# Row sums, minima and norm moments kept apart by graph, late vectors loaded by broadcasting DMAs, and heads' rows of graphs 1 to 3 carried by DMA

## The chip, the cores and the metric

The kernel runs on one Trainium2 chip, on 8 cores that share nothing: each core takes 4 of the 32 graphs and loads all the weights for itself. The metric is the device time of the slowest core, in microseconds (us); smaller is better. Times of one kernel agree within a few tenths of a per cent from run to run.

## The reference, cut to what matters

Two graph layers with a norm ahead of each and a residual around each; `adj` is one 256 x 256 mask for all graphs.

```
h = relu(layernorm(x));  x = x + L0(h, adj)        # x: 32 graphs, 256 nodes, 256 features
h = relu(layernorm(x));  x = x + L1(h, adj)

L0: for each of 4 heads:  Wh = h W;  f1 = Wh a1, f2 = Wh a2
       e[n, m] = leaky(f1[n] + f2[m], 0.01);  p = softmax(mask(e));  head = elu(p Wh)
    out  = elu(attention of the same kind over the 4 heads side by side, with W_out and a_out)
    y    = relu(out w1 + b1) w2 + b2 + out;  L0 = layernorm(y) * gamma + beta
L1: one attention of that kind with W_last, a_last (leaky 0.2);  L1 = [p h | h]
```

## The kernel before, in words

Every core works through its 4 graphs, g = 0 to 3, but not one after the other: the steps of all graphs are woven together. The order is written out in tables, one for each engine (`TENSOR`, `SCALAR`, `VECTOR`, `GPSIMD`, `SYNC`): a line such as `"row h1": (16, 32, 50, 84)` gives the place of the step "row h1" in that engine's queue for graphs 0 to 3. Each engine runs its queue strictly in that order and waits on semaphores for what a step needs, so a step that waits holds up everything behind it on its engine. `PLACE` gives each step of TensorE one of the 8 PSUM banks, and a step waits until the bank's previous user has been read out.

The units are the four heads h0 to h3, "merge" (the second attention of L0) and "last" (the one of L1). For one unit and graph the chain of steps is: `row` (TensorE turns the column f2 into a row on all partitions, two 128 x 128 transposes per unit), `scores` (ScalarE: leaky(row + f1), twice 128 x 256), `mask_and_min` (VectorE, which leaves the row minimum in `row_min`), `exps` (ScalarE, which leaves the row sum in `row_sum`), `invert` (VectorE: `row_rec` = 1 / `row_sum`), `scale`, `turn` (TensorE transposes the weights), `turn_hi` and `turn_lo` (evictions), `attend` (products), then for a head `elu_exps`, `clip`, `elus`, `split_hi`, `split_lo`, and `merge` (products with W_out). Products of heads and merge are made three times with high and low parts for accuracy. f1 and f2 of graphs 1 to 3 come out of the products `values 2` and `values 5`, whose eviction `value_lo` also copies them into `fcol_heads`; the semaphore `fcol_kept` tells of that copy. f1 and f2 of graph 0 come from a product of its own, `fcol`.

At the end of each graph come the norm steps `stats`, `aggregate`, `var_eps` (VectorE), `rsqrt` (GpSimd) and the step that uses it (`norm_x`, `make_x1`, `norm_x1`), for the three norms x, y and x1. The last graph is cut into two halves of nodes, "m0" and "m1".

Before, the tiles `row_min`, `row_sum`, `row_rec`, `ln_stats`, `moments`, `var_eps` and `rstd` exist once and all graphs use the same cells, so three steps wait for the graph before:

```
def exps(g, n):      if g > 0: act.wait_ge(*inverted.whole(f"invert {n}", g - 1))
def invert(g, n):    if g > 0: ... result_left / scaled of graph g - 1
def stats(g, n):     if g > 0: ... rsqrt and the last use of the norm of graph g - 1
```

The vectors a_out, a_last, gamma, beta, b1 and b2 are loaded by six small DMAs of ScalarE's queue as rows of 128, turned by TensorE (`turn_b`), and four of them are spread over all partitions by ten more transposes (`spread_b 0` to `2`), evicted by ScalarE (`keep_b`).

Of the kernel before, what the change touches and what calls it, by code (L numbers as in the profile page):

```python
# [37 lines left out]
    "spread_a 1": (3,),  # L38
    "spread_a 0": (4,),
    "spread_a 2": (5,),  # L40
    "turn_x m1": (6, None, None, None),
    "spread_a 3": (7,),
# [3 lines left out]
    "turn_b": (11,),  # L46
    "whole 1 0": (12,),
    "fcol": (13, None, None, None),
    "turn_x": (None, 14, 28, 60),
    "spread_b 0": (15,),  # L50
    "row h1": (16, 32, 50, 84),
    "row h2": (17, 39, 54, 76),
    "row h3": (18, 31, 53, 78),
    "row h0": (19, 37, 57, 73),
    "whole 0 0": (20,),
    "values 5": (None, 21, 44, 66),
    "values 0": (None, 22, 41, 65),
    "values 1": (None, 23, 48, 83),
    "values 3": (None, 24, 40, 85),
    "turn h1": (25, 42, 62, 95),  # L60
    "values 2": (None, 26, 45, 68),
    "turn h2": (27, 51, 64, 90),
    "values 4": (None, 29, 43, 88),
    "attend h2": (30, 56, 70, 96),
    "turn h0": (33, 58, 72, 94),
    "attend h1": (34, 47, 69, 99),
    "turn h3": (35, 46, 74, 97),
    "attend h0": (36, 61, 80, 101),
    "attend h3": (38, 49, 82, 102),
    "spread_b 1": (52,),  # L70
    "merge 0": (55, 71, 89, 107),
    "merge 1": (59, 75, 87, 106),
    "row merge": (63, 79, 92, 110),
    "spread_b 2": (67,),
    "turn merge": (77, 93, 100, None),
    "attend merge": (81, 98, 104, None),
    "ffn_up": (86, 103, 108, None),
    "ffn_down": (91, 105, 111, None),
    "turn_x1": (109, 116, 128, None),
    "last_values 0": (112, 120, 131, 137),  # L80
    "last_values 1": (113, 119, 130, 138),
# [6 lines left out]
    "ffn_up m0": (None, None, None, 124),
    "ffn_up m1": (None, None, None, 125),
    "ffn_down m0": (None, None, None, 126),  # L90
    "ffn_down m1": (None, None, None, 127),
    "attend last": (129, 134, 141, None),
    "turn_x1 m0": (None, None, None, 135),
    "turn_x1 m1": (None, None, None, 136),
    "turn last m0": (None, None, None, 142),
    "turn last m1": (None, None, None, 143),
    "attend last m0": (None, None, None, 144),
    "attend last m1": (None, None, None, 145),
# [5 lines left out]
    "whole_x m0": (3, None, None, None),  # L104
    "w_hi 1 1": (4,),
    "whole_keep 0 1": (5,),
    "w_hi 1 0": (6,),
    "whole_keep 1 1": (7,),
    "whole_keep 1 0": (8,),
    "o_hi 2": (9,),  # L110
    "x_hi": (None, 10, 29, 71),
    "keep_b 0": (11,),
    "scores h1": (12, 30, 56, 109),
    "scores h2": (13, 42, 59, 102),
    "scores h0": (14, 39, 77, 108),
    "exps h1": (15, 33, 66, 111),
    "exps h2": (16, 50, 68, 113),
    "scores h3": (17, 37, 62, 96),
    "value_hi 1": (None, 18, 54, 120),
    "value_hi 5": (None, 19, 52, 84),  # L120
    "exps h3": (20, 43, 81, 110),
    "turn_hi h1": (21, 44, 78, 124),
    "exps h0": (22, 61, 83, 114),
    "turn_hi h2": (23, 60, 80, 118),
    "value_hi 2": (None, 24, 51, 85),
    "whole_keep 0 0": (25,),
    "value_hi 4": (None, 26, 47, 116),
    "scale h0": (27, 63, None, 121),
    "value_hi 0": (None, 28, 45, 98),
    "value_hi 3": (None, 31, 64, 106),  # L130
    "turn_hi h0": (32, 67, 92, 126),
    "turn_hi h3": (34, 49, 91, 131),
    "elu_exps h2": (35, 69, 88, 127),
    "scale h1": (None, 36, None, None),
    "clip h2": (38, 73, 90, 128),
    "elu_exps h0": (40, 74, 99, 136),
    "elu_exps h1": (41, 58, 87, 132),
    "scale h3": (None, 46, 89, 117),
    "elu_exps h3": (48, 65, 104, 137),
    "scale h2": (None, 53, None, None),  # L140
    "clip h3": (55, None, 105, 138),
    "split_hi h0": (57, None, 103, 142),
    "merge_keep 1": (70, 94, 112, 147),
    "merge_keep 0": (72, 93, 119, 146),
    "keep_b 1": (75,),
    "clip h0": (None, 76, None, None),
    "scores merge": (79, 97, 122, 149),
    "exps merge": (82, 100, 125, 151),
    "keep_b 2": (86,),
    "turn_hi merge": (95, 123, 134, None),  # L150
    "elu_exps merge": (101, 130, 144, None),
    "split_hi h3": (None, None, 107, 143),
    "ffn_relu": (115, 139, 148, None),
# [155 lines left out]
    "w_lo 0 0": (3,),  # L309
    "w_lo 1 1": (4,),  # L310
    "w_lo 1 0": (5,),
    "rsqrt x": (None, 6, 8, 10),
    "o_lo 1": (7,),
    "o_hi 0": (9,),
    "o_hi 3": (11,),
# [1468 lines left out]
```

## Time and profile before

| What | Value |
|---|---|
| Time of 3 runs, median (lowest to highest) | 147.55 us (147.36 to 148.08) |
| Time of the profiled execution | 147.94 us |
| Span of its slowest core, first to last instruction | 146.2 us |
| Spans of its 8 cores | 144.1 to 146.2 us |
| Busy: TensorE, VectorE, ScalarE, GpSimd | 136.1, 118.9, 110.5, 30.2 us |
| HBM read and written by one core | 4.08 MB, 1.05 MB |

Each engine is a queue of its own, and the end is set by whichever chain of waits comes last. A busy share is an average over stages with different limits, so it is read together with the waits of one stage. PE is TensorE, DVE VectorE, ACT ScalarE, POOL GpSimd, SP the engine that issues DMAs.

### The profile page before, as it was taken

To read this page: it belongs to the slowest core of one execution; us is meant where nothing else is said; L and a number is where in the kernel's file an instruction comes from. 1 tells how busy PE (TensorE), PEld (TensorE's weight loads), DVE (VectorE), ACT (ScalarE), POOL (GpSimd) and SP (SyncE) were. 2 spreads that over 40 slices of the span, in tenths; PEclk is the share of its full clock that TensorE was granted. 3 is DMA by queue.
4 is the path that set the end of the run, shared out by engine and by line. 5 is a ranking of instruction groups with operands and counts; after the bars stand their busy time and mean duration, and the time that the engine had idled before them with its cause. 6 is when DMAs were issued, how large, how long until landed. Compare 5 with 4: busy or idle time off the path is not lost.

```text
span 146.2 us, 3049 instructions; the slowest of 8 cores (144.1 to 146.2 us)
## 1 busy us (share of the span) xinstructions
PE 136.1 (93%) x904; PEld 122.8 (84%) x904; DVE 118.9 (81%) x431; ACT 110.5 (76%) x301; POOL 30.2 (21%) x39
## 2 busy tenths in 40 slices
PE   5899899999998999999999999999999999938972
PEld 4863879988897999999999999999899989836742
DVE  0598999989999999799889988669988499774541
ACT  0464699999987998997599998999904899525580
POOL 1377404000784100700000000010160131140010
PEclk9999999999999999999999999999999999995598
DMA  4899700000000000000000000000000000000214
GB/s 99 223 296 272 224 10 0 0 2 2 0 4 0 0 0 4 0 2 0 4 2 0 0 4 0 0 0 2 0 4 2 0 0 0 4 0 0 101 48 140
DMA packets 3963, 5.31 MB, mean 36 GB/s; under 512 B 334, under 2 KB 2412, under 8 KB 3948
## 3 DMA queue, kind: packets, MB, share of 16 engines
q1 hardware_dynamic: 3888, 5.11, 11.9%
q8 instruction: 7, 0.11, 0.3%
q14 instruction: 8, 0.07, 0.2%
q10 hardware_dynamic: 60, 0.02, 0.0%
HBM read 4.08 MB, written 1.05 MB: 35 GB/s over the span
## 4 chain that ended last, share of the span: by engine, by line
PE 71%; DVE 10%; ACT 7%; issue 5%; DMA 4%; DVEq 0%; POOL 0%; SPq 0%; ACTq 0%
PE ps L1506 35%; PE ps L1581 7%; PE ps L1702 5%; PE ps L1609 5%; PE ps L1723 4%; DMA work<-in_L_gnn_W_heads 4%; DVE x L1173 3%; PE ps L1562 3%; PE ps L1746 3%; PE ps L1602 2%; ACT work L980 2%; ACT work L971 2%; PE ps L1621 1%; PE ps L1647 1%; ACT probsT_last L918 1%
## 5 line engine op out<-in xcount | busy, mean ns | idle before, releaser
L1299 DVE CUSTOM_DVE_ANT_0 work<-work,mask_first 128x256 f32<-128x256 f32 x40 | 16.7, 458 | 3.4 <-ACT work L971 3.3
L1506 PE MATMUL ps<-Wo_lo,cat_hi 128*128 128x258 f32 x64 | 18.7, 293 | 0.0
L1506 PE MATMUL ps<-Wo_hi,cat_lo 128*128 128x258 f32 x64 | 18.1, 283 | 0.0
L1506 PE MATMUL ps<-Wo_hi,cat_hi 128*128 128x258 f32 x64 | 18.0, 282 | 0.0
L1581 PE MATMUL ps<-ident,work 128*128 128x128 f32 x96 | 15.2, 281 | 2.8 <-ACT work L980 2.7
L980 ACT ACTIVATE work<-work,row_min_h 128x256 f32<-128x256 f32 x32 | 16.4, 541 | 0.0
L1581 PEld LDWEIGHTS ps<-ident,work 128*128 128x128 f32 x96 | 11.2, 143 | 4.5 <-issue 3.0
L1506 PE MATMUL ps<-probsT_lo,val_hi 128*128 128x256 f32 x48 | 14.3, 299 | 0.0
L1343 DVE SCALAR_TENSOR_TENSOR work<-work,ps 128x512 f32<-128x512 f32 (+1 forms) x21 | 13.5, 652 | 0.6 <-ACT work L1020 0.5
L971 ACT ACTIVATE work<-ps,fcol_heads 128x256 f32<-128x256 f32 x32 | 13.4, 497 | 0.2 <-PE ps L1581 0.2
L1506 PE MATMUL ps<-probsT_hi,val_lo 128*128 128x256 f32 x48 | 13.5, 281 | 0.0
L1506 PE MATMUL ps<-probsT_hi,val_hi 128*128 128x256 f32 x48 | 13.5, 281 | 0.0
L880 POOL TENSOR_TENSOR rstd_x<-var_eps_x,half_neg 128x2 f32<-128x2 f32 (+1 forms) x10 | 6.9, 689 | 30.9 <-DVE var_eps_x L1290 30.9
L880 POOL TENSOR_TENSOR rstd_y<-var_eps_y,half_neg 128x2 f32<-128x2 f32 (+1 forms) x5 | 3.3, 656 | 45.8 <-DVE var_eps_y L1290 45.8
L1506 PE MATMUL ps<-Wv_lo,hT_hi 128*128 128x344 f32 x36 | 12.7, 352 | 0.1
L1014 ACT ACTIVATE work<-ps 128x512 f32<-128x512 f32 (+1 forms) x21 | 12.2, 601 | 0.3 <-PE ps L1609 0.2
L1506 PEld LDWEIGHTS ps<-Wo_lo,cat_hi 128*128 128x128 f32 x64 | 12.1, 189 | 0.1
L1506 PEld LDWEIGHTS ps<-Wo_hi,cat_lo 128*128 128x128 f32 x64 | 12.1, 189 | 0.1
L1506 PEld LDWEIGHTS ps<-Wo_hi,cat_hi 128*128 128x128 f32 x64 | 12.1, 189 | 0.0
L1506 PE MATMUL ps<-Wv_hi,hT_hi 128*128 128x344 f32 x36 | 11.5, 320 | 0.0
L1506 PE MATMUL ps<-Wv_hi,hT_lo 128*128 128x344 f32 x36 | 11.5, 319 | 0.0
L850 POOL TENSOR_TENSOR cat_lo<-work,cat_hi 128x512 fp32r<-128x512 f32 x5 | 6.8, 1362 | 20.6 <-DVE cat_hi L1351 13.7
(134 smaller groups left out, 395.5 us busy)
## 6 DMA issues: line engine op xcount, KB each, us to landing
x_in<-in_x SPq DMA_DIRECT2D x4, 256.0 KB, 8.3
work<-in_L_gnn_W_heads SPq DMA_DIRECT2D x2, 512.0 KB, 6.7
work<-in_L_gnn_W_out SPq DMA_DIRECT2D x3, 256.0 KB, 8.3
out<-x SPq DMA_DIRECT2D x3, 256.0 KB, 2.1
adj_sb<-in_adj SPq DMA_DIRECT2D x1, 256.0 KB, 8.7
x<-in_L_gnn_W_out SPq DMA_DIRECT2D x1, 256.0 KB, 10.3
Wu<-in_L_gnn_w SPq DMA_DIRECT2D x1, 256.0 KB, 9.3
Wd<-in_L_gnn_w SPq DMA_DIRECT2D x1, 256.0 KB, 9.3
```

Source lines behind the costliest of these rows:

```text
L850: nc.gpsimd.tensor_tensor(lo, src, hi.bitcast(F32), ALU.subtract).then_inc(finished.on["pool"], 1)
L880: nc.gpsimd.tensor_tensor(rstd[n][:, at], var_eps[n][:, at], half_neg[:, at], ALU.pow).then_inc(ln_rstd.on["pool"], 1)
L971: nc.scalar.activation(probs[n][:, m, :], src, ACT.Prelu, bias=col[:, m, u.head:u.head + 1], alpha=u.slope).then_inc(scored.on["act"], 1)
L980: nc.scalar.activation(probs[n][:, m, :], probs[n][:, m, :], ACT.Exp, scale=-1.0, bias=row_min[n][:, m:m + 1], accum_out=row_sum[n][:, m:m ...
L1014: nc.scalar.activation(elu_from(n)[:, :, nodes(m)], attended_in(n, g, m), ACT.Exp).then_inc(elu_exp.on["act"], 1)
L1299: nc.vector.tensor_tensor_reduce(probs[n][:, m, :], probs[n][:, m, :], mask[:, m, :], -1.0, 3e38, ALU.add, ALU.min, row_min[n][:, m:m + 1] ...
L1343: nc.vector.scalar_tensor_tensor(out=part, in0=part, scalar=-1.0 if by_act else 1.0, in1=attended_in(n, g, m), op0=ALU.mult, op1=ALU.max). ...
L1506: ins = nc.tensor.matmul(out_ap, l, r, start=first and i == 0, stop=final and i == 2)
L1581: last = nc.tensor.transpose(to, probs[n][:, at, j * P:(j + 1) * P], ident[:])
L1609: last = nc.tensor.matmul(to[:, k, :], merge_vals[g % 2][:, j, k * P:(k + 1) * P], probsT_one[n][:, j, nodes(m)], start=j == 0, stop=j == ...
L1702: last = nc.tensor.matmul(to[:, d, :], Wu[:, k, d * P:(d + 1) * P], elu_from("merge")[:, k, nodes(m)], start=k == 0 and d == 0, stop=k == ...
L1723: last = nc.tensor.matmul(to[at], ff[:, k, nodes(at)], Wd[:, k, :], start=False, stop=k == K - 1, skip_group_check=True)
```

## The change

Three edits, and a new order of all steps with them.

**Cells by graph.** The seven tiles get a dimension for the graph, and the three waits above are gone.

**Late vectors.** a_out, a_last, gamma and beta are loaded by SP straight into all 128 partitions by DMAs whose source repeats (0.26 MB and three times 0.13 MB); b1 and b2 are loaded as columns, 256 elements of 4 bytes each. `turn_b`, `spread_b`, `keep_late` and `keep_b` are gone, and with them eleven transposes.

**Heads' rows.** `BY_DMA` was empty and is now (1, 2, 3): for graphs 1 to 3 the step `row` of the four heads is gone, 24 transposes in all. Instead SP writes f2 of the four heads from `fcol_heads` to DRAM in two DMAs (`rows_out`: 128 x 4 elements each, which land 4 bytes apart by 256 elements), waits for both, and reads each head's row back into all partitions with a DMA (`spread`, 128 x 1 KB). `scores` of those graphs reads this tile in SBUF instead of a PSUM bank, and waits for that DMA.

```
-BY_DMA = ()
+BY_DMA = (1, 2, 3,)
...
-    "row h1": (16, 32, 50, 84),
+    "row h1": (16, None, None, None),
...
+    "rows_out": (None, 0, 5, 10),
+    "spread 3": (None, 1, 8, 13),
...
-        row_sum = {n: sb(f"row_sum_{n}", [P, M]) for n in NAMES}
+        row_sum = {n: sb(f"row_sum_{n}", [P, NB, M]) for n in NAMES}
...
+            def spread_late(name, vector, done):
+                load(late_vector(name), vector.to_broadcast([P, LATE[name]]), done)
+
+            spread_late("a_out", a_out.rearrange("(a d) -> a d", a=1), loaded_a_out)
             for dst, w in ((Wu[:], w1), (Wd[:], w2), (Wl[:, :, 0:O1], W_last)):
                 load(dst, w.rearrange("(k p) o -> p k o", p=P), loaded_ffn)
+            spread_late("a_last", a_last.rearrange("s o a -> a (s o)"), loaded_late)
+            for name, vector in (("gamma", gamma), ("beta", beta)):
+                spread_late(name, vector.rearrange("(a d) -> a d", a=1), loaded_late)
+            for dst, vector in ((b1_col, b1), (b2_col, b2)):
+                sp.dma_start(dst[:], vector.rearrange("(k p) -> p k", p=P), allow_slow_non_contiguous=True).then_inc(loaded_late, 16)
...
-                for reached in rows_kept.all("rows_keep", g):
-                    sp.wait_ge(*reached)
-                sp.dma_start(rows_outside[g % 2], head_rows[g % 2][:]).then_inc(rows_stored[g % 2], 16)
+                sp.wait_ge(fcol_kept, max(fcol_at[name, g] for name in WITH_FOLDS))
+                for m in range(M):
+                    sp.dma_start(rows_outside[g % 2, :, nodes(m)].rearrange("h p -> p h"), fcol_heads[g % 2][:, m, H:2 * H],
+                                 allow_slow_non_contiguous=True).then_inc(rows_stored[g % 2], 16)
...
             def exps(g, n):
 
-                if g > 0:
-                    act.wait_ge(*inverted.whole(f"invert {n}", g - 1))
...
             def invert(g, n, m=None):
 
-                if g > 0:
-                    for reached in result_left.all("last_result", g - 1) if n == "last" else scaled.all(f"scale {n}", g - 1):
-                        dve.wait_ge(*reached)
```

**The order of SP's queue.** After the weights and the late vectors SP now has this for graphs 1 and 2 (`fcol_heads1` is graph 1's tile, `head_spread1` holds the four rows read back; x4 are the four heads):

```order
L784 DMA x_in3<-in_x 128x512
L820 DMA rows_outside<-fcol_heads1 128x4x1 [waits fcol_kept]
L820 DMA rows_outside<-fcol_heads1 128x4x1
L828 DMA head_spread1<-rows_outside 128x256 [waits rows_stored1] x4
L820 DMA rows_outside<-fcol_heads0 128x4x1 [waits fcol_kept]
L820 DMA rows_outside<-fcol_heads0 128x4x1
L828 DMA head_spread0<-rows_outside 128x256 [waits rows_stored0] x4
```

Before, SP had nothing to do between its last load and the first store of a result; now graph 1's rows wait for `fcol_kept` there.

**ScalarE ahead of graph 1's first scores.** Before, the stretch ahead of them reads so (`row_rec_h0` belongs to `scale h0`, `val1_hi` to `value_hi` of graph 1, `hT0_hi` to `x_hi` of graph 2, and the last row but one is graph 1's first `scores`):

```order
L918 ACTIVATE val1_hi<-ps 128x336
L918 ACTIVATE val_whole<-ps 128x512
L918 ACTIVATE val1_hi<-ps 128x344
L987 ACTIVATE work<-work,row_rec_h0 128x256 x2
L918 ACTIVATE val1_hi<-ps 128x344
L918 ACTIVATE hT0_hi<-ps 128x512
L971 ACTIVATE work<-ps,fcol_heads1 128x256 x2
L918 ACTIVATE val1_hi<-ps 128x344
```

Now, behind both evictions that `fcol_kept` needs (`value_hi 5` and `value_hi 2`) and one `exps`, it reads so, and the last row is graph 1's first `scores`:

```order
L953 ACTIVATE work<-ps,fcol_heads0 128x256 x2
L960 ACTIVATE work,row_sum_h2<-work,row_min_h2 128x256 x2
L967 ACTIVATE work<-work,row_rec_h1 128x256 x2
L913 ACTIVATE val1_hi<-ps 128x344
L913 ACTIVATE probsT_merge<-ps 128x512
L967 ACTIVATE work<-work,row_rec_h2 128x256 x2
L913 ACTIVATE val_whole<-ps 128x512
L960 ACTIVATE work,row_sum_h0<-work,row_min_h0 128x256 x2
L913 ACTIVATE val1_hi<-ps 128x344
L913 ACTIVATE probsT_last<-ps 128x512
L913 ACTIVATE hT0_hi<-ps 128x512
L953 ACTIVATE work<-head_spread1,fcol_heads1 128x256 x2
```

The two evictions of graph 1's scores columns moved ahead of most of graph 0's softmax, and the scores' source is `head_spread1` in place of a bank.

**VectorE near the end.** Before, the last norm of graph 3 (its two halves are the rows `x1n1<-x1_3`) has the masks of graph 2's last attention between its halves (`row_rec_last` in the first row is `invert last` of graph 0):

```order
L1309 RECIPROCAL row_rec_last<-row_sum_last 128x2
L1290 TENSOR_SCALAR var_eps_x1<-moments_x1 128x1
L1429 TENSOR_SCALAR x1n1<-x1_3,moments_x1,rstd_x1 128x256
L1299 ISA work,row_min_last<-work,mask_last 128x256
L1299 ISA row_min_last 128x1
L1299 ISA work,row_min_last<-work,mask_last 128x256
L1299 ISA row_min_last 128x1
L1429 TENSOR_SCALAR x1n1<-x1_3,moments_x1,rstd_x1 128x256
L1477 SCALAR_TENSOR_TENSOR x1_0<-ps,row_rec_last,x1_0 128x128 x2
```

Now the result of graph 0 (`x1_0<-ps`) stands between the halves, and the masks behind them:

```order
L1255 RECIPROCAL row_rec_last<-row_sum_last 128x2
L1239 TENSOR_SCALAR var_eps_x1<-moments_x1 128x1
L1375 TENSOR_SCALAR x1n1<-x1_3,moments_x1,rstd_x1 128x256
L1423 SCALAR_TENSOR_TENSOR x1_0<-ps,row_rec_last,x1_0 128x128 x2
L1375 TENSOR_SCALAR x1n1<-x1_3,moments_x1,rstd_x1 128x256
L1248 ISA work,row_min_last<-work,mask_last 128x256
```

The first row is the one that `exps last` of graph 1 waited for before, since both graphs wrote one `row_sum_last`; it waits for it no more.

## Rows read from the trace of the kernel before

**Rows 1.** The page: the span of the slowest core.

```profile
span 146.2 us, 3049 instructions; the slowest of 8 cores (144.1 to 146.2 us)
```

**Rows 2.** Busy time of each engine by stretch (us, count), granted TensorE clock, DMA.

```profile
20.00:120.00 100.00, 99.45 (x712) 94.15 (x711) 89.65 (x305) 86.77 (x237) 17.78 (x18) 1.00 0.01 1
131.40:138.30 6.90, 6.29 (x27) 5.21 (x28) 3.25 (x14) 3.62 (x13) 0.10 (x1) 0.51 0.10 38
```

**Rows 3.** The chain that ended last, in time: start, length, work.

```profile
17.20 0.87 PE ps L1562 x8
```

**Rows 4.** Timeline of ScalarE, two stretches: start, length, line, operation.

```profile
17.50 0.59 ACT L918 ACTIVATE late<-ps 128x512 f32<-128x512 f32 x1
...
30.36 0.46 ACT L918 ACTIVATE val_hi<-ps 128x344 fp32r<-128x344 f32 x1
30.69 0.61 ACT L918 ACTIVATE probsT_last<-ps 128x512 f32<-128x512 f32 x1
31.17 0.53 ACT L980 ACTIVATE work<-work,row_min_h 128x256 f32<-128x256 f32 x1
...
32.16 0.61 ACT L918 ACTIVATE probsT_merge<-ps 128x512 f32<-128x512 f32 x1
...
33.11 0.94 ACT L987 ACTIVATE work<-work,row_rec_h 128x256 f32<-128x256 f32 x2
33.91 0.87 ACT L971 ACTIVATE work<-ps,fcol_heads 128x256 f32<-128x256 f32 x2
34.63 0.68 ACT L1020 ACTIVATE work<-work 128x512 f32<-128x512 f32 x1
```

**Rows 5.** Timeline of VectorE around graph 1's features and values.

```profile
17.64 0.69 DVE L1363 SCALAR_TENSOR_TENSOR hT_lo<-ps,hT_hi 128x512 fp32r<-128x512 f32 x1
18.24 0.42 DVE L1173 CUSTOM_DVE_ANT_0 x<-work,late 128x256 f32<-128x256 f32 x1
...
27.00 0.14 DVE L1375 COPY fcol_heads<-ps 128x8 f32<-128x8 f32 x1
...
27.48 0.15 DVE L1375 COPY fcol_heads<-ps 128x8 f32<-128x8 f32 x1
```

**Rows 6.** Timeline of VectorE, then of GpSimd, at 41 us.

```profile
40.71 0.41 DVE L1299 CUSTOM_DVE_ANT_0 work<-work,mask_first 128x256 f32<-128x256 f32 x1
...
41.05 1.51 DVE L1299 CUSTOM_DVE_ANT_0 work<-work,mask_first 128x256 f32<-128x256 f32 x1
...
40.87 1.41 POOL L850 TENSOR_TENSOR cat_lo<-work,cat_hi 128x512 fp32r<-128x512 f32 x1 [1.23 <-DVE cat_hi L1351]
```

**Rows 7.** DMAs: SP's queue, a store (KB each, us to landing), SP's timeline.

```profile
q1 hardware_dynamic: 3888, 5.11, 11.9%
...
out<-x SPq DMA_DIRECT2D x2, 128.0 KB, 1.7
...
4.21 1.92 SPq L799 DMA_DIRECT2D work<-in_L_gnn_W_out  x3
```

**Rows 8.** Timelines near the end: TensorE, ScalarE, VectorE, GpSimd; in brackets idle before.

```profile
128.04 1.06 PE L1746 MATMUL ps<-Wl,h1T 128*128 128x130 f32 x8
131.37 1.09 PE L1581 MATMUL ps<-ident,work 128*128 128x128 f32 x4 [2.27 <-ACT work L980]
...
136.40 2.07 PE L1746 MATMUL ps<-Wl,h1T 128*128 128x130 f32 x8 [0.20 <-ACT h1T L918]
...
139.02 0.41 PE L1562 MATMUL ps<-ident,last_vals 128*128 128x128 f32 x2
...
130.62 0.51 ACT L980 ACTIVATE work<-work,row_min_last 128x256 f32<-128x256 f32 x1 [2.90 <-DVE row_rec_last L1309]
...
133.56 0.42 DVE L1299 CUSTOM_DVE_ANT_0 work<-work,mask_last 128x256 f32<-128x256 f32 x1 [2.46 <-ACT work L971]
...
134.27 0.41 DVE L1429 TENSOR_SCALAR x1n<-x,moments_x,rstd_x 128x256 f32<-128x256 f32 x1
...
130.81 0.70 POOL L880 TENSOR_TENSOR rstd_x<-var_eps_x,half_neg 128x1 f32<-128x1 f32 x1 [0.42 <-DVE var_eps_x L1290]
```

More of the change, by code:

```diff
@@ L88 @@
[L88 to L98, printed above, removed]
+    "whole 0 0": (11,),
@@ L147 @@
[L147 to L153, printed above, removed]
-    "scale merge": (None, None, 129, None),
-    "clip h1": (None, None, None, 133),
-    "add_b2": (None, 135, 145, None),
-    "split_hi h2": (None, None, None, 140),
-    "split_hi h1": (None, None, None, 141),
-    "x1_keep": (150, 157, 170, None),
@@ new lines @@
+    "scores h3": (11, 29, 60, 116),
+    "scores h2": (12, 41, 70, 94),
+    "scores h1": (13, 31, 61, 92),
+    "exps h3": (14, 43, 78, 119),
+    "value_hi 5": (None, 15, 44, 76),
+    "value_hi 2": (None, 16, 42, 72),
+    "exps h1": (17, 35, 68, 98),
+    "scores h0": (18, 36, 58, 95),
+    "exps h2": (19, 51, 83, 103),
+    "scale h1": (20, None, 77, 107),
+    "value_hi 0": (None, 21, 55, 85),
+    "turn_hi h3": (22, 52, 96, 130),
+    "scale h2": (23, 57, None, None),
+    "whole_keep 1 0": (24,),
@@ L399 @@
-    "turn last m1": (None, None, None, 0),
-    "attend last m0": (None, None, None, 2),
-    "attend last m1": (None, None, None, 0),
+    "whole 0 1": (4,),
+    "whole 1 1": (1,),
+    "whole 0 0": (5,),
+    "fcol": (2, None, None, None),
+    "turn_x": (None, 5, 1, 1),
+    "row h3": (2, None, None, None),
+    "row h0": (1, None, None, None),
+    "row h1": (3, None, None, None),
+    "row h2": (0, None, None, None),
+    "values 5": (None, 5, 6, 6),
+    "values 2": (None, 2, 2, 1),
+    "whole 1 0": (3,),
@@ new lines @@
+    "attend merge": (5, 2, 3, None),
+    "ffn_up": (5, 2, 6, None),
+    "ffn_down": (5, 6, 5, None),
+    "turn_x1": (7, 7, 5, None),
+    "last_values 0": (7, 3, 5, 7),
+    "last_values 1": (3, 7, 7, 6),
+    "turn merge m0": (None, None, None, 6),
+    "row last": (3, 2, 7, 6),
+    "turn merge m1": (None, None, None, 2),
+    "attend merge m0": (None, None, None, 6),
+    "attend merge m1": (None, None, None, 2),
+    "ffn_up m0": (None, None, None, 6),
+    "turn last": (5, 2, 5, None),
@@ L931, in o_hi @@
                 hi_copy(out_columns(Wo[0], i), raw_out_rows(i), out_hi)
-            def keep_b(i):
-                first, width = SPREADS[i]
-                act.wait_ge(*late_spread.whole(f"spread_b {i}", 0))
-                hi_copy(late[:, first * P:(first + width) * P], bank(f"spread_b {i}", 0)[:, 0:width * P], late_ready)
             def whole_x(g, m):
@@ L1532, in spread_a @@
                 spread(a_cols, 4 * h, 4, bank(f"spread_a {h}", 0), a_spread)
-            def spread_b(i):
-                freed(pe, f"spread_b {i}", 0)
-                pe.wait_ge(*late_kept.whole("keep_late", 0))
-                spread(late_cols, *SPREADS[i], bank(f"spread_b {i}", 0), late_spread)
-            def rows(g):
-                freed(pe, "rows", g)
-                pe.wait_ge(fcol_kept, max(fcol_at[name, g] for name in WITH_FOLDS))
-                for m in range(M):
-                    last = nc.tensor.transpose(bank("rows", g)[0:H, m * P:(m + 1) * P], fcol_heads[g % 2][:, m, H:2 * H], ident[:])
-                last.then_inc(rows_made.on["pe"], 1)
             def row(g, n):
@@ L1750, in _ @@
             pe.wait_ge(constants_made, CONSTANTS)
-            steps = {"turn_a": turn_a, "turn_b": turn_b, "spread_a": spread_a, "spread_b": spread_b, "rows": rows, "row": row, "turn": turn,
+            steps = {"turn_a": turn_a, "spread_a": spread_a, "row": row, "turn": turn,
                      "attend": attend, "turn_x": turn_x, "whole": whole, "fcol": fcol, "values": values, "merge": merge,
```

697 lines of the change are left out of this document (318 added, 379 removed).

## Prediction

> **What bounds the kernel now.** I read the windows by stage first, then the chain that ended last, then the timelines of the places where the chain leaves TensorE. The windows show two different kernels. From 20 to 120 us TensorE is busy for 99.45 of 100 us, VectorE for 89.65 and ScalarE for 86.77 [rows 2]: there TensorE sets the pace, but the other two have only 10 to 13 us of slack over the whole stretch, so work taken off TensorE is worth its length only while they keep up. From about 131 us to the end it is a chain of small steps between engines, at a granted clock of 0.51 for 7 us [rows 2], the lower of the two levels.
>
> In that tail the reader should see one knot. `exps last` of graph 1 on ScalarE started at 130.62 after 2.90 us of idle, and what ended the idle was the reciprocal of graph 0's row sums on VectorE. TensorE waited 2.27 us for these exps, and behind that turn it had the row from which ScalarE makes graph 2's last scores. VectorE waited 2.46 us for those scores, and the second half of graph 3's norm stood behind this wait: it ran at 134.27, though GpSimd had its reciprocal root ready at 131.51 [rows 8]. So a wait for a shared cell of graph 0 travelled over three engines to the last graph. While it lasted TensorE idled, and behind it the clock was at the lower level: the eight products with Wl that took 1.06 us at 128.04 took 2.07 at 136.40 [rows 8].
>
> **The change part by part.** *TensorE loses transposes.* Eight of them take 0.87 us on the chain, 0.109 each [rows 3]. Graphs 1 to 3 lose 24, the late vectors ten that stand in busy stretches: 34 x 0.109 = 3.7 us. The eleventh, `turn_b`, stands just ahead of a wait for the head folds and counts nothing.
>
> *ScalarE.* A `scores` pair from a bank paces at 0.72 us (33.91 to 34.63), a `scale` pair, whose source is SBUF, at 0.80 (33.11 to 33.91) [rows 4]. `scores` of the heads now reads SBUF: 12 pairs x 0.08 = 1.0 us more. The three `keep_b` go; the first took 0.59 as profiled [rows 4], the second has its size and the third half of it, so about 1.2 us less. Net nothing. VectorE loses one small eviction.
>
> *The rows' way over DRAM.* It must be shorter than the time that the order leaves between `fcol_kept` and the first `scores` of graph 1. I work out that time from rows. Without `keep_b 0`, ScalarE can start graph 0's scores at 17.50, where `keep_b 0` stood [rows 4]. Three pairs of scores (0.72 each), one `exps` (31.17 to 32.16, 0.99) and two value evictions (0.33 each) bring it to 21.3. From there to graph 1's scores it has three `exps`, one scores pair, two `scale` (0.80), two value evictions and four copies of 128 x 512 (0.48) [rows 4]: 7.9 us, so it arrives at 29.2. VectorE starts `x_lo` at about 17.6 and takes 0.60; then come three mask pairs and a fold of the same kind (a half paces at 0.34), one value eviction with its copy (0.48, 27.00 to 27.48) and the last copy [rows 5, 6]: `fcol_kept` comes at 21.7. That leaves 7.5 us, and I take 7.0, since waits between engines will delay the copy more than the scores. For graphs 2 and 3 the same sum over the new order leaves about 8.5 us.
>
> The way itself: the trace of before has no DMA with 4-byte pieces, so I bound it. Issue: three loads of 256 pieces cost SP 1.92 us, 0.64 each [rows 7]; a `rows_out` has 512 pieces, a `spread` 128 pieces, so by count 1.28 and 0.32, and two `rows_out` cost 0.6 (if count doesn't matter) to 2.6. Packets: queue 1 used 11.9% of 16 engines' 146.2 us for 3888 packets [rows 1, 7], 0.072 us for one of 1.3 KB on average; the 1024 pieces of 4 bytes are 64 per engine, so nothing to 4.6 us. Landing: 1.7 us for a 128 KB store [rows 7], counted once for the write and once for the read. From below 0.6 + 1.7 + 0.3 + 1.7 = 4.3, from above 2.6 + 4.6 + 1.7 + 0.3 + 1.7 = 10.9. The pieces carry 1/300 of such a packet's bytes, so I take a third of its price, and the issue half hidden behind the packets: 1.3 + 1.5 + 1.7 + 0.3 + 1.7 = 6.5 us. That fits into 7.0, with little to spare; each us beyond would be ScalarE idle, since it is otherwise full there. The other three heads' rows follow 0.3 us apart, and their scores are further apart than that.
>
> The Trainium skill's page "DMA: Bandwidth & Descriptors" speaks against this edit: its section "Rules for kernel authors" says that a strided last dimension becomes one descriptor per element and should be rearranged, and that a plain DMA with a rearranged pattern is the wrong way to transpose. No row of before shows such a transfer. The page's fixed 2.0 us per DMA (section "Anatomy of one DMA"), twice, would make 4.0 us plus the issue, an estimate inside my bounds.
>
> *The late loads.* They add 0.64 MB to the queue. By queue 1's own bytes and time [rows 1, 7], a_out's 0.26 MB cost 0.26 / 5.11 x 0.119 x 146.2 = 0.9 us. W_out, the load ahead of it, had landed when the fold at 18.24 read it [rows 5]; so a_out is there by 19.1. The first fold that reads it now stands behind two mask pairs, not before 19.6. The others are first read tens of us later. I cost them at nothing; if a_out came late, VectorE would wait with graph 1's masks behind it, us for us.
>
> *GpSimd moved.* VectorE's half mask at 41.05 took 1.51 us instead of 0.41 while GpSimd ran a low part of 1.41 [rows 6]. In the new order GpSimd's high and low parts of W_out stand at 16 to 23 us, beside graph 0's masks, where nothing can fill TensorE; I charge one such collision, 1.1 us. TensorE's gain thus is 3.7 - 1.1 = 2.6 us.
>
> *The tail.* From 131.51 (the root) to 139.02 (graph 3's last row) before took 7.5 us [rows 8]. In the new order the half norm stands behind graph 0's result alone. Then: result 0.6, half norm 0.41, its turn and eviction 0.4 each, the products 1.06 at the higher clock, their eviction 0.3, and 0.3 for handoffs, 3.5 us in all. Where a row of [rows 8] has no such step, 0.3 and 0.4 are estimates from copies and transposes of its size. Gain 4.0. What follows the row, about 7 us to the end of the span, I leave as it is: the clock may well fall there, as it did before behind an idle TensorE.
>
> **Sum.** 2.6 + 4.0 = 6.6 us. The profiled execution took 147.94 us, span 146.2 [rows 1]; it stands 0.4 above the median of 147.55. 147.94 - 6.6 = 141.3, against the median 140.9; I say 141.2.
>
> **The rivals.** *TensorE's relief goes nowhere.* If VectorE and ScalarE, with 10 to 13 us of slack in 100 but in the wrong places, become the pace in 20 to 70 us, or if the clock falls earlier in a tail that now begins earlier, only the tail's 4.0 is left: 143.5. For it: both were over 86% busy. Against: their total work stays the same. *The rows come late.* At a way of 9.5 us ScalarE stalls 2.5 + 1.0 + 1.0 in the three graphs: 141.2 + 4.5 = 145.7. For it: every piece is 4 bytes, the page's rule above. Against: it needs a packet price near that of full ones. *Slower than before.* The same way over DRAM, past the point where the three stalls eat both gains: 3 x way - 24 = 6.4 + 0.7, so from 10.4 us on; at the upper bound of 10.9 it would be 141.2 + 8.7 = 149.9. For it: the bound is worked out from real packets. Against: two bounds must be met at once, and ScalarE's idle time later in the graphs would take some of it back. *The tail doesn't change.* If graph 1's exps, freed from graph 0's reciprocal, meet another wait of the same length (their masks, or the products ahead in TensorE's queue), and the transposes are absorbed: 147.5.
>
> **How the numbers follow.** The forecast gets 0.60, with a range of its own of 139 to 143; relief nowhere 0.17; rows late 0.11; slower 0.06; tail unchanged 0.06. Half a per cent is what a measurement of this kernel can tell from no change. Faster takes the first three, less 0.01 of the third's upper end, 0.87; slower takes its case and that 0.01, 0.07; same 0.06. The lower end is without collision and with a tail of 3 us, 147.5 - 3.7 - 4.5 = 139.3, and 0.8 less for the case that ScalarE's 1.2 us from `keep_b` count early on while the scores' 1.0 are hidden later: 138.5; the upper end of 146.0 reaches over the middle of the late rows. Left out are the last two cases and the ends of the others, just under 0.2.
>
> **What would show it.** In the profile after: no idle of ScalarE ahead of graph 1's first scores (a stall there names the DMA `head_spread`); landing of `rows_out` and `spread` together near 6.5 us; TensorE gap-free from about 20 us, with graph 3's merges done 2 to 4 us earlier; no wait of `exps last` for a reciprocal of the graph before; the second half norm within 1 us of its root; the row of graph 3 about 3.5 us behind that root. Wrong it would be made by stalls on `head_spread` in all three graphs, by VectorE stretched by GpSimd at 17 to 23 us for more than a collision, or by a low clock over the whole tail.

## The result and the profile after

| Kernel | Time of 4 executions, median (lowest to highest) | Ratio to before, 95% interval |
|---|---|---|
| before | 147.81 us (147.36 to 148.08) | |
| with the change | 196.84 us (193.88 to 198.39) | 1.318 (1.306 to 1.331) |

The forecast was 141.2 us with a range of 138.5 to 146.0. Its sign was wrong, and it missed the time by 55.6 us: the change is almost a third slower.

In some executions of every kernel, and in all executions of some, two to eight of the cores had a lower granted clock (0.76 to 0.83) than the others and took 3 to 19 us longer, so below I compare executions without it where there are any, and else cores without it, the undisturbed ones (rows of the change are from core 0).

The first view is the list of waits of the kernel with the change (engine, line, what it waited for: us in total, how often, the longest).

```profile
ACT work L953 <- DMA head_spread<-rows_outside: 45.2, 3, 16.7
...
SPq L828 <- DMA rows_outside<-fcol_heads: 33.7, 2, 17.1
```

ScalarE waited three times, once a graph, for rows that came back from DRAM: 45.2 us of this core's span of 189.8. Before that SP itself stood up to 17.1 us between the write and the read, until the semaphore told that the write had landed (below: until it was acknowledged). The chain that ended last shows the same six pieces in time (start, length, what):

```profile
24.32 17.10 DMA rows_outside<-fcol_heads
41.44 3.95 DMA head_spread<-rows_outside
...
58.19 17.65 DMA rows_outside<-fcol_heads
75.86 5.78 DMA head_spread<-rows_outside
...
96.71 16.91 issue
113.68 4.88 DMA head_spread<-rows_outside
```

The write is the long half on this core (the third one, 95.79 to 113.68, stands there as "issue"). Not on all: in nine of the 24 cases of core and graph (on cores 1, 3, 5 and 7) the write was acknowledged after 8.7 to 10.7 us, and then the read took 12.5 to 15.8 us more. From the first issue of the write to the first scores it was 19.5 to 24.6 us in every case. And the DMA engines do next to nothing while the write lasts; these are windows of the same core (busy us and count of TensorE, its loads, VectorE, ScalarE, GpSimd; then clock, DMA share, GB/s):

```profile
20.00:120.00 100.00, 56.62 (x354) 52.64 (x354) 48.59 (x179) 50.76 (x142) 11.40 (x10) 0.79 0.12 23
...
59.20:75.50 16.30, 7.71 (x62) 7.09 (x60) 6.73 (x19) 5.55 (x15) 2.37 (x2) 0.87 0.03 1
```

In 59 to 75 us the 16 engines were busy for 3% of the time. So it is not the packets on these engines that take long but what lies between them and the acknowledgement. Against [rows 2], TensorE fell from 99.45 busy us in 20 to 120 us to 56.62, and its clock from 1.00 to 0.79. Behind a stall the clock was still low: from the first scores of graph 1 to the next stall core 0 took 19.6 us at a clock of 0.86, where core 0 of the run without the way (e5) took 18.4 at 1.00. Over the whole span its work beside the stalls took 4 us more than there (144.6 and 140.6); that all of this is the clock is likely, but no run tested it.

ScalarE ahead of graph 1's first scores, and VectorE's two copies that `fcol_kept` tells of ([rows 4, 5] before):

```profile
30.69 0.68 ACT L913 ACTIVATE hT_hi<-ps 128x512 fp32r<-128x512 f32 x1
45.50 0.91 ACT L953 ACTIVATE work<-head_spread,fcol_heads 128x256 f32<-128x256 f32 x2 [14.13 <-DMA head_spread<-rows_outside]
...
23.17 0.17 DVE L1321 COPY fcol_heads<-ps 128x8 f32<-128x8 f32 x1
23.74 0.14 DVE L1321 COPY fcol_heads<-ps 128x8 f32<-128x8 f32 x1
```

ScalarE came at 31.4 and the columns were there at 23.9: the time that the order leaves is 7.5 us. The way from there to the scores took 21.6.

The tail (GpSimd's last reciprocal root, VectorE's second half norm, TensorE's products and graph 3's row; [rows 8] before):

```profile
179.05 0.70 POOL L875 TENSOR_TENSOR rstd_x<-var_eps_x,half_neg 128x1 f32<-128x1 f32 x1 [0.32 <-DVE var_eps_x L1239]
...
179.85 0.41 DVE L1375 TENSOR_SCALAR x1n<-x,moments_x,rstd_x 128x256 f32<-128x256 f32 x1
...
180.95 1.23 PE L1671 MATMUL ps<-Wl,h1T 128*128 128x130 f32 x8
182.72 0.40 PE L1487 MATMUL ps<-ident,last_vals 128*128 128x128 f32 x2
```

From the end of the root to the row it took 3.0 us instead of 7.5: this part did what was forecast, under 45 us of stalls.

### The profile page after: what moved, and what is told of

The parts are those of the page before. It is cut to its first block, busy times and chain, and to the rows that moved or that the text cites. A ratio compares the mean times of both kernels' runs of the same rounds, so it can differ in the third digit from the quotient of the medians.

```text
span 195.8 us, 2934 instructions; the slowest of 8 cores (188.4 to 195.8 us)
## 1 busy us (share of the span) xinstructions
PE 149.8 (77%) x869; PEld 135.7 (69%) x869; DVE 117.9 (60%) x430; ACT 111.7 (57%) x297; POOL 31.0 (16%) x40
## 4 chain that ended last, share of the span: by engine, by line
PE 50%; DMA 34%; DVE 6%; ACT 4%; issue 2%; SPq 1%; POOL 0%; DVEq 0%; ACTq 0%; POOLq 0%
DMA rows_outside<-fcol_heads 23%; PE ps L1452 21%; DMA head_spread<-rows_outside 12%; PE ps L1648 4%; PE ps L1627 4%; PE ps L1506 4%; PE ps L1546 3%; PE ps L1534 3%; DVE x L1135 3%; ACT work L953 2%; PE ps L1671 2%; PE ps L1527 2%; PE ps L1446 1%; PE ps L1660 1%; PE ps L1642 1%
## 5 line engine op out<-in xcount | busy, mean ns | idle before, releaser
L1506 PE MATMUL ps<-ident,work 128*128 128x128 f32 x96 | 17.0, 310 | 26.8 <-ACT probsT_merge L913 13.7
L1248 DVE CUSTOM_DVE_ANT_0 work<-work,mask_first 128x256 f32<-128x256 f32 x40 | 15.8, 429 | 33.8 <-ACT work L953 33.8
L953 ACT ACTIVATE work<-head_spread,fcol_heads 128x256 f32<-128x256 f32 x24 | 10.6, 500 | 43.4 <-DMA head_spread<-rows_outside 43.4
L1452 PE MATMUL ps<-Wo_lo,cat_hi 128*128 128x258 f32 x64 | 21.3, 333 | 12.0 <-ACT merge_vals L913 12.0
L1452 PEld LDWEIGHTS ps<-Wo_lo,cat_hi 128*128 128x128 f32 x64 | 15.1, 235 | 12.4 <-ACT merge_vals L913 12.3
L1452 PE MATMUL ps<-Wo_hi,cat_lo 128*128 128x258 f32 x64 | 20.5, 320 | 0.0
L1452 PE MATMUL ps<-Wo_hi,cat_hi 128*128 128x258 f32 x64 | 20.4, 319 | 0.0
L1101 DVE TENSOR_TENSOR probsT_lo<-ps,probsT_hi 128x512 fp32r<-128x512 f32 x12 | 8.1, 683 | 17.3 <-ACT probsT_hi L913 17.1
L1452 PE MATMUL ps<-probsT_lo,val_hi 128*128 128x256 f32 x48 | 16.4, 342 | 0.0
L1452 PEld LDWEIGHTS ps<-Wo_hi,cat_lo 128*128 128x128 f32 x64 | 15.1, 236 | 0.0
L1452 PE MATMUL ps<-probsT_hi,val_hi 128*128 128x256 f32 x48 | 15.1, 314 | 0.0
L1452 PE MATMUL ps<-probsT_hi,val_lo 128*128 128x256 f32 x48 | 15.1, 314 | 0.0
L1452 PEld LDWEIGHTS ps<-Wo_hi,cat_hi 128*128 128x128 f32 x64 | 15.0, 235 | 0.0
L1452 PE MATMUL ps<-Wv_hi,hT_lo 128*128 128x344 f32 x36 | 12.5, 347 | 0.0
L1452 PE MATMUL ps<-Wv_hi,hT_hi 128*128 128x344 f32 x36 | 12.5, 347 | 0.0
```

Of the source, the lines that this page charges most:

```text
L953: nc.scalar.activation(probs[n][:, m, :], src, ACT.Prelu, bias=col[:, m, u.head:u.head + 1], alpha=u.slope).then_inc(scored.on["act"], 1)
L1101: nc.vector.tensor_tensor(lo, src, hi.bitcast(F32), ALU.subtract).then_inc(finished, 1)
L1248: nc.vector.tensor_tensor_reduce(probs[n][:, m, :], probs[n][:, m, :], mask[:, m, :], -1.0, 3e38, ALU.add, ALU.min, row_min[n][:, g, m:m + ...
L1452: ins = nc.tensor.matmul(out_ap, l, r, start=first and i == 0, stop=final and i == 2)
L1506: last = nc.tensor.transpose(to, probs[n][:, at, j * P:(j + 1) * P], ident[:])
```

## Experiments

Theory A: the way over DRAM is the whole loss, and the other edits gain what was forecast; within it, A1: DRAM takes the small pieces one by one. The rivals are named in the expectations. All kernels run beside the kernel before on the same chip.

**No way at all (e1, and again as e5).** `rows_out` and `spread` go, `scores` reads gamma.

```
-    src = head_spread[g % 2][:, u.head, :]
+    act.wait_ge(loaded_late, 16 * LATE_LOADS)
+    src = late_vector("gamma")
```

> The changed kernel without the heads' rows' way over DRAM: no rows_out and no spread; the scores of graphs 1 to 3 read the gamma vector, which lies in SBUF early, in place of f2's row (so the rows' values are left out; all instructions of the engines stay). Theory A (the way over DRAM is the whole loss, the other edits gain what was forecast): 139 to 143.5 us, no idle of ScalarE over 2 us ahead of any scores. Rival C (the new order or the late vectors lose time by themselves, the way only part of it): 146 us or more, with another long wait in its trace.

> The first kernel without the way (gamma in place of the rows, whose values are left out) once more, beside the next three. Theory A: by the four cores that showed the full clock in its first run (spans of 137.7 to 139.1 us), a time of 139.5 to 141 us against 147.6 for the kernel before. Rival C: 146 us or more.

The undisturbed cores of the profiled e1:

```profile
core 4: 139.1 us, clock 0.988
core 5: 138.4 us, clock 1.000
core 6: 138.4 us, clock 1.000
core 7: 137.7 us, clock 1.000
```

In e5 the six undisturbed cores gave 138.2 to 141.0, where the kernel before has 144.1 to 146.2 [rows 1]. About 2 us lie around the span and the slowest core counts, so an execution of only such cores would take 141 to 143 us, an estimate: inside the expectation of e1, up to 2 us above that of e5, and far from rival C. Without the way the forecast of 141.2 would have been right in sign and inside its range, but up to 2 us too low. Core 5's tail in e1, the same rows as above:

```profile
127.62 0.70 POOL L870 TENSOR_TENSOR rstd_x<-var_eps_x,half_neg 128x1 f32<-128x1 f32 x1 [0.33 <-DVE var_eps_x L1234]
...
128.41 0.41 DVE L1370 TENSOR_SCALAR x1n<-x,moments_x,rstd_x 128x256 f32<-128x256 f32 x1
...
131.29 0.40 PE L1482 MATMUL ps<-ident,last_vals 128*128 128x128 f32 x2
```

**The read alone (e4).** `rows_out` goes, `spread` reads four rows of x.

```
-    sp.dma_start(head_spread[g % 2][:, h, :], rows_outside[g % 2, h:h + 1, :].to_broadcast([P, N]))
+    sp.dma_start(head_spread[g % 2][:, h, :], x[g, h:h + 1, :].to_broadcast([P, N]))
```

> Only the reading half of the way: the four spreads of a graph read rows of the input x in DRAM (so the rows' values are left out), issued by SP at the same place, and nothing is written ahead of them. Theory A1 (the write is the slow half, the slow reads were queued behind writes not yet finished): 1.75 us of issue and 2 to 4 us to landing, hidden: within 2 us of the run without a way, 139 to 145 us. Rival B (the repeated read is slow by itself): the reads of graph 1 take over 10 us again, ScalarE idles 3 us or more ahead of its scores, 146 us or more.

Its executions took 158.27 to 159.47 us; their undisturbed cores had spans of 137.6 to 140.7, like those of e1 and e5 (137.0 to 141.0). The trace shows no idle time ahead of a graph's first scores on any core, and the reads landed in 3.2 us (the median of the slowest core):

```profile
head_spread<-in_x SPq DMA_DIRECT2D x12, 128.0 KB, 3.2
```

So a source in DRAM that is read 128 times isn't slow by itself; rival B falls.

**By SBUF instead of DRAM (e3).**

```
-    sp.dma_start(rows_outside[g % 2, :, nodes(m)].rearrange("h p -> p h"), fcol_heads[g % 2][:, m, H:2 * H], ...)
+    for h in range(H):
+        sp.dma_start(rows_inside[g % 2][h:h + 1, nodes(m)], fcol_heads[g % 2][:, m, H + h:H + h + 1])
```

> The rows are written to four partitions of an SBUF tile instead of DRAM, still in 1024 pieces of 4 bytes a graph (eight transfers of 128 pieces, since a transfer goes to one partition), and spread from there to all partitions. Theory A1 (it is DRAM that is slow with the small writes): way about 3 us issue, 2 us landing, 0.4 us issue, 2 to 4 us landing, 8 to 9 us in all; ScalarE idles at most 2 us a graph, 141 to 148 us. Rival A3 (pieces of 4 bytes cost the DMA engines their time wherever they land): the way stays over 15 us, 165 us or more.

204.2 to 206.4 us; the four undisturbed cores of the profiled one took 195.9 to 199.8. A1's time was missed, and A3's number came true without its cause, since the two halves of the way changed places. The DMAs (KB each, us to landing):

```profile
head_spread<-rows_inside SPq DMA_DIRECT2D x12, 128.0 KB, 13.7
...
rows_inside<-fcol_heads SPq DMA_DIRECT2D x24, 0.5 KB, 2.0
```

A transfer of 128 pieces of 4 bytes landed in 2.0 us at the median, and SP issued the read 6.5 to 8.3 us after the first of eight such transfers, most of that for issuing them. So the pieces are not slow in the engines (A3 falls). But reading one SBUF partition 128 times took 13.7 us at the median of four in a row, where DRAM took 3.2.

**Half as many pieces (e10).** Only two heads are written; the others read the same rows.

> The change with rows_out for two heads only: 512 pieces of 4 bytes a graph instead of 1024; the other two heads read the same two rows (so their rows' values are left out), everything else as with the change. Theory A1 (the number of small writes sets how late they are acknowledged): from SP's first issue of the write to its issue of the read 5 to 10 us instead of 9 to 19, way 12 to 15 us instead of 22 to 24, 160 to 175 us. Rival A2 (a fixed time): 190 us or more.

199.56 to 201.52 us; its six cores at a clock of 0.87 to 0.89 took 184.7 to 188.9, the six of the change at 0.87 took 188.4 to 191.8. SP's timeline of core 5:

```profile
22.99 1.01 SPq L820 DMA_DIRECT2D rows_outside<-fcol_heads  x2
39.01 1.75 SPq L828 DMA_DIRECT2D head_spread<-rows_outside  x4
```

16 us from write to read, for half the pieces, and 20.2 to 24.8 us from the write to the scores on all cores and graphs. A1, as I had put it, falls: the number of small writes does not set the time. A fixed time (A2) was the one left standing, until the next run.

**The same pieces, 64 bytes apart (e11), then 16 (e13) and 32 (e14).** The tile in DRAM gets a last dimension of 16 (4, 8) elements, of which the first is written; the read is e4's.

```
-    rows_outside = nc.dram_tensor("rows_outside", (2, H, N), F32).ap()
+    rows_outside = nc.dram_tensor("rows_outside", (2, H, N, 16), F32).ap()
```

> The change with its 1024 pieces of 4 bytes a graph written 64 bytes apart instead of side by side; SP waits for them as with the change, then reads rows of the input x (so the rows' values are left out). Theory A1a (the pieces are slow because sixteen of them fall into one 64-byte stretch of DRAM and are merged one after another): SP waits 2 to 4 us, 138 to 150 us. Theory A1b (every small write costs, wherever it goes): SP waits 8 to 19 us as with the change, 180 us or more.

> As the run with the pieces 64 bytes apart, but 16 bytes apart: four pieces to a 64-byte stretch, 1024 pieces of 4 bytes a graph; then the read of rows of x (so the rows' values are left out). Theory A1a (time by the number of pieces that fall into one stretch, sixteen of them costing 8 to 19 us): a quarter of that and the fixed part, SP waits 4 to 7 us; stalls of ScalarE of 0 to 3 us a graph, 140 to 150 us. Rival A1c (any two pieces in one stretch cost the whole delay): SP waits 8 to 19 us, 175 us or more.

> The same with 32 bytes between the pieces, two to a 64-byte stretch. Theory A1a: SP waits 3 to 6 us, within 2 us of the run with 64 bytes. Rival A1c: 8 to 19 us, 175 us or more. If this run is slow and the one with 64 bytes was not, the stretch is 64 bytes or more; if both are alike and the one with 16 bytes is slower, it may be 32.

64 bytes apart: an execution of 145.25 us, and on core 0 3.0 us from write to read. The undisturbed cores of e13 and e14 took 140.3 to 146.6 and 138.7 to 143.7 us. SP's timelines of e11 (core 0) and e13 (core 6):

```profile
24.45 0.92 SPq L820 DMA_DIRECT2D rows_outside<-fcol_heads  x2
27.43 2.37 SPq L828 DMA_DIRECT2D head_spread<-in_x  x4
```

```profile
24.29 0.92 SPq L820 DMA_DIRECT2D rows_outside<-fcol_heads  x2
28.18 1.77 SPq L828 DMA_DIRECT2D head_spread<-in_x  x4
```

The table takes from each core and graph (24 cases) the time between SP's first issue of the write and its first issue of the read; all writes but the last row's are into DRAM:

| Pieces of a graph's write | Lowest | Median | Highest |
|---|---|---|---|
| 1024 of 4 bytes, side by side (the change) | 8.7 us | 16.3 us | 19.8 us |
| 512 of 4 bytes, side by side (e10) | 7.3 | 15.1 | 18.6 |
| 1024 of 4 bytes, 16 bytes apart (e13) | 3.5 | 4.7 | 6.1 |
| 1024 of 4 bytes, 32 bytes apart (e14) | 2.7 | 3.1 | 5.5 |
| 1024 of 4 bytes, 64 bytes apart (e11) | 2.5 | 3.7 | 6.4 |
| 256 of 16 bytes, side by side (e7) | 1.9 | 3.4 | 8.5 |
| 4 of 1 KB (e9) | 1.2 | 1.3 | 1.6 |
| 1024 of 4 bytes, side by side, into SBUF, eight transfers (e3) | 6.5 | 7.3 | 8.3 |

So what is slow is many pieces that lie close together in DRAM: with 4 bytes from one to the next 15 to 16 us at the median, with 16 bytes and more 3 to 5. A1b and A1c fall, and the waits that A1a had given came out at the medians. Its picture is not shown: the stretch may be 32 or 64 bytes or much longer, since only the distance was changed, and whether e13 is slower than e14 and e11 is open, as their ranges overlap. What happens in the memory no trace shows.

**Pieces of 16 bytes (e2, and again as e7).** The four heads of a node lie side by side in DRAM; `scores` reads every fourth element.

```
-    src = head_spread[g % 2][:, u.head, :]
+    src = head_spread[g % 2][:, :, u.head]
```

> The rows are written to DRAM in pieces of 16 bytes (node by node, the four heads side by side: 256 pieces a graph instead of 1024 of 4 bytes), read back by one transfer of 4 KB per partition, and scores reads every fourth element. Theory A1 (DRAM takes the small writes one by one, so their number sets how late the write is acknowledged): from SP's issue of the write to its next issue a quarter of the 8 to 18 us, 2.5 to 5 us; the whole way about 10 us, stalls of ScalarE of 1 to 3 us a graph, 143 to 151 us. Rival A2 (a write to DRAM and its read have a long fixed time whatever the pieces): stalls and time as with the change, 185 us or more. Rival B (the read, one source repeated 128 times, is the slow half): the way is over 15 us still, 165 us or more.

> The rows written in pieces of 16 bytes and read back as 4 KB per partition, once more. In its first run the stalls of ScalarE ahead of a graph's first scores were 0 to 2.4 us. Theory A1: 0 to 4 us more than the kernel without the way, 140 to 145 us, so faster than the kernel before. Rival: the reads of 2 MB more make the rest of the kernel slower, 146 us or more.

In e2 the stalls were 0 to 2.4 us; it took 160.70 to 162.84 us, its undisturbed cores 149.1 to 151.8. In e7 the stalls were up to 5.4, and one execution took 152.72 us: slower than before, as the rival had said. Its reason is a part at most. The costliest lines of core 5, e7 first, then e5 (busy us, mean ns, idle before):

```profile
L950 ACT ACTIVATE work<-head_spread,fcol_heads 128x256 f32<-128x256 f32 x24 | 16.6, 750 | 6.7 <-DMA head_spread<-rows_outside 6.7
```

```profile
L948 ACT ACTIVATE work<-late,fcol_heads 128x256 f32<-128x256 f32 x24 | 10.9, 533 | 0.0
```

6.7 us are stalls (the read of 4 KB a partition landed after 5.3 us at the median there), and 5.7 us come from ScalarE's own reading: 750 ns instead of 533 where it takes every fourth element. If both count in full, they are 12.4 of the 13.2 us between the two spans (151.4 and 138.2).

**Rows of 1 KB (e9), and GpSimd kept still (e15).** TensorE turns f2 of all heads at once, and the write has four pieces, as in the lines that the change took out of the branch unused before.

```
+    for m in range(M):
+        last = nc.tensor.transpose(bank("rows", g)[0:H, m * P:(m + 1) * P], fcol_heads[g % 2][:, m, H:2 * H], ident[:])
...
-    sp.dma_start(rows_outside[g % 2, :, nodes(m)].rearrange("h p -> p h"), fcol_heads[g % 2][:, m, H:2 * H], ...)
+    sp.dma_start(rows_outside[g % 2], head_rows[g % 2][:])
```

> The change, but f2 of the four heads is turned by TensorE once (two transposes a graph, 128 x 4 to 4 x 128, one eviction of 4 x 256 by VectorE), written to DRAM as four rows of 1 KB and spread as in the change; two scores steps and two evictions change places so that the rows have 0.5 us more. Theory A1 (only the small pieces are slow): 0.4 us issue, 2 us landing, 0.4 us issue, 3.2 us landing, stalls of ScalarE of at most 1 us a graph: 1 to 3 us more than the kernel without the way, 141 to 143.5 us. Rival A2 (a write to DRAM with a read behind it is slow whatever the pieces): stalls of 5 us or more a graph, 155 us or more.

> The version with rows of 1 KB, where GpSimd makes graph 2's reciprocal root before it begins with the parts of W_out, so that it stands still while VectorE normalizes graph 1 and masks graph 0's first scores. If that collision holds the first graph back on the path (VectorE's normalization took 1.89 us instead of 0.71 on one core): 0.5 to 1.5 us faster than that version, 142.5 to 143.6 us. If the collision only moves to the next steps of a VectorE that is busy all the time: within 0.4 us of 144.1 to 144.6 us.

e9: 144.14 and 144.56 us, 0.6 to 1.1 us above the highest that A1 had given; no idle time ahead of a graph's first scores on any core, and at most 0.9 us ahead of the others. SP's timeline of core 0:

```profile
24.92 0.34 SPq L824 DMA_DIRECT2D rows_outside<-head_rows  x1
26.20 1.77 SPq L831 DMA_DIRECT2D head_spread<-rows_outside  x4
```

1.3 us from write to read. A way over DRAM is quick and fits; A2 falls for good. What still holds this version back stands on its slowest core, 6 (142.0 us), in VectorE's norm of graph 1 beside GpSimd's low part:

```profile
16.88 1.97 DVE L1385 TENSOR_SCALAR xn<-x_in,moments_x,rstd_x 128x256 f32<-128x256 f32 x2
...
16.90 1.18 POOL L848 TENSOR_TENSOR Wo_lo<-x,Wo_hi 128x512 fp32r<-128x512 f32 x1
```

On the five cores where they did not meet it took 0.73, and these had spans of 138.5 to 139.9, the other three 140.7 to 142.0. In e15, with GpSimd's step moved, it took 0.73 on all eight, the slowest core 140.9, and one execution 143.03 us: inside the expected gain, though on single executions.

**What the transposes are worth (e6).**

```
+    if n in HEADS and g > 0:
+        for j in range(M):
+            nc.tensor.transpose(bank(f"turn {n}", g)[:, j * P:(j + 1) * P], ident[:], ident[:])
```

> As the kernel without the way, and TensorE makes two transposes more ahead of each turn of the heads of graphs 1 to 3 (24 in all, of the identity, into the turn's own bank ahead of the turn; nothing reads them). Theory A (TensorE sets the pace in the middle, so a transpose is worth its length): 24 x 0.109 = 2.6 us more than without them. Rival D (the middle's pace is set elsewhere, the transposes fall into gaps): within 0.7 us.

I compare the stretch from the start of graph 1's first value products to the start of graph 3's last `ffn_down` half, on the six undisturbed cores of each run: without the 24 it is 102.9 to 104.1 us (e5, median 103.2), with them 104.4 to 105.3 (median 104.9). So 1.7 us, about halfway between the two expectations: by A's price, a third of them fell into gaps.

**The cells alone (e8).** The kernel before, with the first edit only.

> The kernel before with the first edit alone: the seven tiles get a cell for each graph and the three waits on the graph before are dropped; order, late vectors and rows as before. Theory A, tail term: exps last of graph 1 no longer waits 2.9 us for graph 0's reciprocal, so the knot goes and the tail shortens by 2 to 4 us: 143.5 to 145.5 us. Rival E (the shared cells cost nothing, since the queues' own order holds the same steps back, and the tail's gain is the new order's): within 0.7 us of before.

143.37 and 143.69 us; ratio to before 0.972 (0.968 to 0.975): at the lower end of the expected 143.5 to 145.5; rival E falls. The rows of its core 5 that answer to [rows 8]:

```profile
132.30 1.49 PE L1737 MATMUL ps<-Wl,h1T 128*128 128x130 f32 x8
134.33 0.40 PE L1553 MATMUL ps<-ident,last_vals 128*128 128x128 f32 x2
...
127.66 0.50 ACT L978 ACTIVATE work<-work,row_min_last 128x256 f32<-128x256 f32 x1
...
131.46 0.41 DVE L1420 TENSOR_SCALAR x1n<-x,moments_x,rstd_x 128x256 f32<-128x256 f32 x1
...
130.56 0.70 POOL L880 TENSOR_TENSOR rstd_x<-var_eps_x,half_neg 128x1 f32<-128x1 f32 x1 [0.33 <-DVE var_eps_x L1284]
```

The exps of 130.62 no longer wait, the half norm follows its root by 0.2 us though the masks still stand ahead of it, and root to row takes 3.1 us.

**The waits put back (e12).** e1 with the three waits on the graph before.

> The kernel without the way (gamma in place of the rows, whose values are left out) with the three waits on the graph before put back (exps for the reciprocal, the reciprocal for the use, stats for the norm), in the new order. Theory A, tail term: exps last of graph 1 again waits for graph 0's reciprocal and the tail grows by 2 to 4 us over the run without the waits: 142 to 145 us. Rival F (the new order, with the half norm ahead of the masks, takes the knot away by itself): within 0.7 us.

149.33 and 149.76 us, spans of 143.3 to 147.6: more than A had said. ScalarE on core 5:

```profile
126.68 0.51 ACT L957 ACTIVATE work<-work,row_min_last 128x256 f32<-128x256 f32 x1 [4.66 <-DVE row_rec_last L1259]
```

The wait of 2.90 in [rows 8] is 4.66 here, and root to row takes 8.2 to 9.3 us. Rival F falls: the new order needs the cells apart, more than the old one did.

## Why the prediction was wrong

**The step that failed** is the price of the rows' way: "The pieces carry 1/300 of such a packet's bytes, so I take a third of its price", with a landing "counted once for the write and once for the read". I looked for the cost in the packets and in the queue. It lies behind them: in 59 to 75 us the DMA engines were busy for 3% of the time, and SP waited for the acknowledgement. 6.5 us was forecast; from `fcol_kept` to the scores it took 21.6 in graph 1 on core 0. Of the sum's terms, issue, packets and landing of the write were 4.5 us and took 17.5; issue and landing of the read were 2.0 and took 4.1. The upper bound of 10.9 failed too, for it was built of whole packets and a landing of 1.7 us, a row of a store with long pieces: it bounded what the engines do, not the wait for the acknowledgement. Why DRAM acknowledges close short pieces so late stays open. The rival "slower than before" had the place and the mechanism right (three stalls that eat the gains), with half the price, and 0.06 was too small a chance for a case whose only bound came from another kind of transfer. The Trainium skill, cited there against the edit (page "DMA: Bandwidth & Descriptors"), has the sentence that I should have weighed in its section on the anatomy of one DMA: waiting for the write to be confirmed "can cause a surprisingly long delay especially when the write target is HBM". For short pieces side by side the runs agree, with 16.3 us in DRAM against 7.3 in SBUF by the same measure; for rows of 1 KB they show no such delay (1.3 us). That section is on DMAs that GpSimd issues, and these are SP's, so its 2.0 us, taken twice in the prediction, were an estimate from another path.

**The time that the order leaves** was right: 7.0 to 7.5 forecast, 7.5 on core 0. It is a difference, and both of its ends came 2.2 us later than in the sum (31.4 and 23.9 for 29.2 and 21.7), so only the difference was right, and how much of that is luck no run tells. In graphs 2 and 3 it was 7.3 and 8.5, for 8.5 forecast. The sum for the stalls, three ways less 24, holds as well: with core 0's 21.6, 24.0 and 22.9 us from write to scores it gives 44.5, against 45.2.

**TensorE.** 2.6 us were forecast for the middle. From graph 1's first value products to graph 3's last `ffn_down` half the kernel before takes 105.8 to 106.1 us on its eight cores, e1 and e5 102.5 to 104.1: about 2.9. The parts were less exact: 24 transposes gave 1.7 instead of 2.6. And e1 and e5 carry no rows. Where rows of 1 KB are carried, the stretch takes 104.1 to 105.0 (e9) and 103.9 to 106.4 us (e15), a gain of about 1.8 and 1.3 at the median. At the end even less of it is left: e15, with all three edits and a way that works, took 143.03 us, and the cells alone (e8) 143.37 and 143.69.

**GpSimd.** One collision of 1.1 us was charged, on graph 0's masks. It cost 1.2, but on graph 1's norm and on some of the cores only: three of eight in e9, five of eight in e5, four of eight in the change. Since the slowest core counts, that is nearly always a full charge.

**The late loads** cost no wait: on core 0 the first fold of a_out began at 21.65, straight behind the mask ahead of it.

**The tail** was right: 3.5 us forecast from root to row, 3.0 measured in the change and without the way, with the clock at the higher level (1.00 from 172 to 183 us in the change; the eight products took 1.23 us in place of 2.07). The cause was right as well: e8 takes the knot away by the cells alone, e12 brings it back.

## What to carry to other kernels

A DMA that writes pieces of 4 bytes side by side into DRAM must be priced by its acknowledgement, not by its packets: make the pieces long first (two transposes and one eviction did it here) and then use DRAM. A bound that is made of rows of another kind of transfer is no bound; where the trace has no row of the operation, a case that turns the sign deserves more than a few in a hundred. A cell that two iterations share is a wait through every queue behind it: giving each its own gained 4 us with no other edit, the surest 3% of this study and most of what all three edits gained together once the way worked (e15).

## What the runs showed of the hardware

- Writes of 4 bytes into DRAM, side by side: 16.3 us to the next issue at the median, nearly the same for half as many, 3.1 to 4.7 us when 16 to 64 bytes apart. On three cores graph 2's write was acknowledged after 8.7 to 8.8 us, but from the read's issue to the scores it then took 15.1 to 15.8; on the other five it was 16.1 to 19.4 and 4.5 to 5.9. All eight had their rows between 80.2 and 83.8 us. That looks like one backlog of all cores' writes, though the cores exchange no data; no run had a single core write, so it stays open.
- Reading one SBUF partition for all 128: 7.1 to 18.6 us for 128 KB with four reads in a row, 13.7 at the median (e3), against 3.2 from DRAM (e4).
- ScalarE reading every fourth 4-byte element of SBUF: 750 ns for 128 x 256 (e7), instead of 533 in e5 and 498 for the same tile without the step in the change. The Trainium skill's page "SBUF — State Buffer" (section "Door 1: The DMA port swizzle") has lines of 16 bytes, lets each access that crosses to a new one pay, and names 4 fp32 elements as how far one can stride for free; here a step of four, which is in a new line each time, was not free.
- VectorE's norm, with one large operand in SBUF, was held up by a GpSimd operation about as long as the mask of [rows 6] with two: 1.97 instead of 0.73 us a pair (e9).
